# The middle bodies of a software-pipelined kernel written out instead of run as a loop of two bodies

### What is the reference?

```python
x = x + conv_ref(_gn(x), weight, A_w, se_w1, se_w2)   # group norm, 3x3 convolutions, sigmoid gate
#   w = weight * A_w
#   a = sigmoid(conv3x3(relu(conv3x3(x, se_w1)), se_w2));  out = conv3x3(x, w) * a
t = _to_tokens(x)                                     # 3136 tokens of 64 channels per image
t = t + attn_ref(_ln_t(t), W_qkv, W_out, b_out)       # linear attention, 4 heads of 32
#   k = softmax(k over tokens);  context = k^T v;  out = (q context) W_out + b_out
t = t + ffn_ref(_ln_t(t), router_w, w1, b1, w2, b2)   # 8 experts, the best 2 weighted per token
#   h = gelu(tokens @ w1[e] + b1[e]);  out = out + combine[:, e] * (h @ w2[e] + b2[e])
x = _from_tokens(t, x)
```

### Which lines change?

`pipeline` calls the body ten times with Python integers, on each of the five engines. No `Fori`, no register, no branch back is left; the tests for image 0 lose their type check. What is computed, the order of the work on each engine, the buffers and the semaphores stay as they are.

```diff
-def pipeline(eng, body):
-
-    for it in (-1, 0):
-        body(image(it + 1), image(it), image(it - 1))
-    with eng.Fori(0, B // 2 - 1) as r:
-        body(Img(r * 2 + 2, 0, r + 1), Img(r * 2 + 1, 1, r), Img(r * 2, 0, r))
-        body(Img(r * 2 + 3, 1, r + 1), Img(r * 2 + 2, 0, r + 1), Img(r * 2 + 1, 1, r))
-    for it in (B - 1, B):
+def pipeline(body):
+
+    for it in range(-1, B + 1):
         body(image(it + 1), image(it), image(it - 1))
...
-                if isinstance(c.n, int) and c.n == 0:
+                if c.n == 0:
...
-            pipeline(pe, body)
+            pipeline(body)
```

More of the change, by code:

```diff
@@ L413, in _ @@
             sp.dma_start(conv_all[:], conv_pack).then_inc(conv_loaded, 16)
-            pipeline(sp, body)
+            pipeline(body)
         @block.gpsimd
@@ L506, in body @@
                     store(m)
-            pipeline(pool, body)
+            pipeline(body)
         @block.scalar
@@ L514, in split_image @@
             def split_image(c, k):
-                act.wait_ge(xn_ready, k + 1 if isinstance(c.n, int) and c.n == 0 else c.n + NCK)
+                act.wait_ge(xn_ready, k + 1 if c.n == 0 else c.n + NCK)
                 wait(act, conv_mm, (c.n - 1) * NCK)
@@ L661, in body @@
                     act.wait_ge(w_ready, 1)
-            pipeline(act, body)
+            pipeline(body)
         @block.vector
@@ L781, in gn_stat @@
                 if k == 0:
-                    first = isinstance(c.n, int) and c.n == 0
+                    first = c.n == 0
                     dve.wait_ge(x_first if first else x_loaded[c.par], c.pair * 32 + 32)
-                if k == FIRST and isinstance(c.n, int) and c.n == 0:
+                if k == FIRST and c.n == 0:
                     dve.wait_ge(x_loaded[0], 32)
@@ L1034, in body @@
                 add_experts(m, 3)
-            pipeline(dve, body)
+            pipeline(body)
         @block.tensor
@@ L1121, in se_planes @@
             def se_planes(c, st):
-                if st == 0 and isinstance(c.n, int) and c.n == 0:
+                if st == 0 and c.n == 0:
                     pe.wait_ge(planes_ready, 1)
```

### Where does the old version spend its time?

How to read it: one execution, slowest core, us unless ns; L and a number is a source line. 1 busy time by engine, 2 the same in 40 slices (tenths; PEclk the granted TensorE clock), 3 DMA queues, 4 the chain that set the end, 5 groups by cost and what they waited for, 6 DMA issues and landing times.

```text
span 801.0 us, 19055 instructions
## 1 busy us (share of the span) xinstructions
PE 664.7 (83%) x7032; PEld 410.7 (51%) x7032; DVE 502.2 (63%) x1178; ACT 428.3 (53%) x763; POOL 242.7 (30%) x382
## 2 busy tenths in 40 slices
PE   0666695899889987999889986999889988994695
PEld 0444463555546554656546554656546555653342
DVE  6655265766677575765777565865777566455653
ACT  1234454666466546576466546676456556654442
POOL 0142524243252225143342235152343134112000
PEclk9985898899999998899999999999989998996798
DMA  6350204020510131120510141120511100100011
GB/s 176 87 124 1 44 24 105 1 45 2 128 37 13 39 89 44 41 45 4 126 41 12 34 93 39 42 44 6 124 42 22 24 7 1 42 2 0 16 26 41
DMA packets 6532, 36.70 MB, mean 46 GB/s; under 512 B 1248, under 2 KB 1824, under 8 KB 5536
## 3 DMA queue, kind: packets, MB, share of 16 engines
q1 hardware_dynamic: 5152, 28.96, 16.2%
q0 software_dynamic: 1280, 6.42, 3.4%
HBM read 21.19 MB, written 6.42 MB: 34 GB/s over the span
## 4 chain that ended last, share of the span: by engine, by line
PE 52%; DVE 22%; issue 10%; ACT 9%; POOL 4%; DMA 1%; DVEq 0%; ACTq 0%; SPq 0%; POOLq 0%
PE pz L1306 10%; PE py L1286 5%; PE pc L1286 5%; PE pt L1161 4%; PE pc L1149 4%; DVE ss L835 3%; DVE hg L985 3%; PE pc L1313 2%; ACT xc L551 2%; PE pb L1313 2%; PE pt L1076 2%; PE pz L1212 2%; ACT sq L552 2%; PE pt L1252 2%; PE pt L1138 2%
## 5 line engine op out<-in xcount | busy, mean ns | idle before, releaser
L612 ACT ACTIVATE hid<-pz 128x392 f32<-128x392 f32 x256 | 126.1, 499 | 118.0 <-PE pz L1306 116.9
L1306 PE MATMUL pz<-split,w 128*128 128x392 f16 x512 | 135.2, 347 | 33.6 <-DVE hg L985 25.8
L462 POOL TENSOR_TENSOR split_tok<-xln,split_tok 98x512 f16<-98x512 f32 x64 | 78.0, 1244 | 142.0 <-ACT split_tok L561 142.0
L985 DVE TENSOR_TENSOR hg<-pb,hid 128x392 f32<-128x392 f32 x128 | 72.2, 564 | 55.4 <-ACT hid L612 52.4
L443 POOL TENSOR_TENSOR xp<-xf,xp 64x784 f16<-64x784 f32 x30 | 48.1, 1634 | 146.3 <-ACT xp L519 146.3
L985 DVE TENSOR_TENSOR hg<-pc,hid 128x392 f32<-128x392 f32 x128 | 72.2, 564 | 30.7 <-ACT hid L612 29.3
L1306 PEld LDWEIGHTS pz<-split,w 128*128 128x128 f16 x512 | 37.3, 102 | 87.5 <-DVE hg L985 57.1
L1286 PE MATMUL pc<-hg,all 128*64 128x392 f32 x256 | 58.7, 539 | 9.8 <-DVE hg L985 9.8
L455 POOL TENSOR_TENSOR res<-res,cg 128x392 f32<-128x392 f32 x32 | 31.6, 1018 | 109.7 <-DVE cg L925 109.7
L580 ACT ACTIVATE expk<-pt 98x512 f32<-98x512 f32 x64 | 37.4, 597 | 46.1 <-PE pt L1161 46.1
L840 DVE TENSOR_TENSOR xln<-xc,root 98x504 f32<-98x504 f32 x64 | 48.9, 798 | 20.9 <-POOL root L482 20.3
(11 more groups left out here) (213 smaller groups left out, 1242.8 us busy)
## 6 DMA issues: line engine op xcount, KB each, us to landing
xf<-in_x SPq DMA_DIRECT2D x14, 784.0 KB, 8.2
res<-in_x SPq DMA_DIRECT2D x16, 392.0 KB, 10.7
out_y<-t POOLq DMA_DIRECT2D x16, 392.0 KB, 4.6
xs<-xp SPq DMA_DIRECT2D x8, 420.5 KB, 3.9
xs<-xp SPq DMA_DIRECT2D x8, 413.2 KB, 5.7
zsh<-zt SPq DMA_DIRECT2D x72, 12.7 KB
all<-in_pack SPq DMA_DIRECT2D x1, 907.5 KB, 10.4
xf<-in_x SPq DMA_DIRECT2D x2, 448.0 KB, 6.4
```

The lines of the kernel that those rows point to most:

```text
L462: g.tensor_tensor(split_tok[:, t, C:P], xln[:, t, :], split_tok[:, t, 0:C], ALU.subtract).then_inc(done, 1)
L612: s.activation(hid[j % 2][:], pz[j % 2][:, 0:CK], ACT.Gelu, scale=1.0 / (TS * WS)).then_inc(h_act, 1)
L985: v.tensor_tensor(hg[j % 4][:], pw[j % 2][:, 0:CK], hid[j % 2][:], ALU.mult).then_inc(hg_ready, 1)
L1306: last = mm(pz[j % 2][:, 0:CK], w1_16[:, part, p, :], split2[m.par][:, o:o + CK], start=(part == 0), stop=(part == 1))
```

### How long did it take before?

| | |
|---|---|
| time, median of 3 runs | 800.37 us (800.19 to 800.56) |
| the profiled execution, its own time | 802.63 us |
| its span in the trace | 801.0 us |
| mean granted TensorE clock | 0.938 |
| PE / PEld busy | 664.7 us (83%) / 410.7 us (51%) |
| DVE / ACT / POOL busy | 502.2 us (63%) / 428.3 us (53%) / 242.7 us (30%) |
| chain that ended last, by engine | PE 52%, DVE 22%, issue 10%, ACT 9%, POOL 4%, DMA 1% |
| instruction queues q8 and q14 | 60 and 40 packets, 0.98 and 0.33 MB |

### Faster or slower?

Faster: a run takes 1.1% less time than it did.

| | before | written out |
|---|---|---|
| time, median | 800.46 us (796.25 to 801.76, 6 runs) | 790.49 us (789.29 to 794.34, 6 runs) |
| ratio, 95% interval | 1 | 0.9893 (0.9873 to 0.9914) |
| the profiled execution, its own time | 802.63 us | 794.34 us |
| its span | 801.0 us | 792.6 us |
| mean granted TensorE clock | 0.938 | 0.938 |

The account below looks back on a forecast made before the run. TensorE was taken to bound the middle bodies, busy about nine tenths of the time. From 800.4 us, 4.9 for idle time at the branches and 1.0 for the clock were subtracted, giving 794.5 us, range 789.5 to 798.0 us.

Parts of the forecast that it names:

- TensorE idles 2.13 and 2.78 us at the branches, 4.9 us go: At the ends of the loop's first and second rounds, TensorE's idle time before the next body goes, saving 4.9 us.
- I count nothing for the waits on registers: In the group norm's chain, 1.0 us both written out and in the loop, so replacing register waits gains nothing.
- The clock may give 1 us more: At TensorE's first matmuls after both branches, most slowness stays; an estimated 1 us is gained for both together.
- Fetching fresh instructions all through stalls TensorE: In each of six middle bodies, one 2.5 us stall: 15 us paid, about 810 us; chance of slower 0.06.

### Why was the prediction right, and which of its terms was missing?

The kernel got faster for the reason given, the branch back, and the time forecast, 794.5 us with a range of 789.5 to 798.0 us, held the measured 790.49 us. The gain was larger than forecast, 10.0 us by the medians against 5.9 us.

The main cause is the pair of branches back at the end of the loop's first and second round: in the trace of the kernel before, TensorE's compare-and-branch there lasted 3.32 and 3.26 us, and 0.08 us behind the last round, where it is not taken. Over such a branch TensorE went from its last product to the next body's first matmuls in 3.71 and 3.65 us; written out it takes 0.82 us. That is 2.9 + 2.8 = 5.7 us. With the loop left on TensorE alone the kernel took 796.05 us, 5.6 us more than written out on all engines, and TensorE idled 3.16 and 3.17 us at the branches. An empty loop of two rounds put on TensorE at the same two places of the written-out kernel, a branch back to the instruction before it, cost nothing: 791.22 us in two runs, and the two branches lasted 0.23 and 0.35 us, hidden under the product. So it is not the branch itself but going back over a round of two bodies. Nor is it the work on registers at the loop's head, which falls into the 0.29 us from the branch's end to the next matmul, or the other engines' branches, as TensorE's took 3.62 us with only TensorE in the loop. That instructions are fetched again shows in the packets: the loop fetched five more on TensorE's instruction queue than the written-out program, and one of them starts about 1 us into each of the two long branches. It takes about 1 us; what fills the 1.3 us or so from its end to the branch's end is not shown.

The Trainium skill bears on both kinds of branch. "Runtime: NRT & Kernel Launch", section "Instruction fetch mechanics", says that instructions are prefetched in sequence and that a taken branch to a target outside the current window stalls until the target's page is fetched; the branches of 3.3 us and the extra packets agree. "Advanced Engine Details and Errata", section "Control Flow Timing", gives about 108 ns for a compare-and-branch. The trace differs: 76 to 83 ns where it is not taken, 228 and 349 ns back to the instruction before it, and 3.3 us over a round of two bodies.

Point by point:

- **"TensorE idles 2.13 and 2.78 us at the branches, 4.9 us go": right, but sized low.** The idle time understates the branch, which starts while the last product is still running: the first product ran at low clock, 1.58 us in place of 0.88, and the branch went on beneath it. From start to start the two branches are 5.7 us.
- **"I count nothing for the waits on registers": this step failed.** It was read from the group norm's chain on VectorE, which indeed takes the same with registers and with constants (3.05 and 3.02 us from its first copy to the scaling). But ahead of each body's last product three waits follow each other: the last of a root guess, then one for ACT and one for TensorE. There the chain of waits of the kernel before shows VectorE's queue at work between `root` and `hg`, and that of the written-out kernel doesn't. The timelines of DVE, with GpSimd's pair from that of POOL, before and then written out:

```profile
311.37 2.28 POOL L462 TENSOR_TENSOR split_tok<-xln,split_tok 98x512 f16<-98x512 f32 x2 [1.96 <-ACT split_tok L561]
312.89 0.79 DVE L848 TENSOR_SCALAR var<-ss 98x16 f32<-98x16 f32 x1
313.70 0.17 DVE L671 TENSOR_SCALAR rt<-var 98x16 int32<-98x16 int32 x1
313.92 0.17 DVE L672 TENSOR_SCALAR root<-rt 98x16 int32<-98x16 int32 x1
314.28 0.57 DVE L985 TENSOR_TENSOR hg<-pb,hid 128x392 f32<-128x392 f32 x1 [0.19 <-DVE root L672]
```

```profile
313.58 2.27 POOL L457 TENSOR_TENSOR split_tok<-xln,split_tok 98x512 f16<-98x512 f32 x2 [1.87 <-ACT split_tok L556]
315.19 0.69 DVE L843 TENSOR_SCALAR var<-ss 98x16 f32<-98x16 f32 x1
315.92 0.17 DVE L666 TENSOR_SCALAR rt<-var 98x16 int32<-98x16 int32 x1
316.12 0.17 DVE L667 TENSOR_SCALAR root<-rt 98x16 int32<-98x16 int32 x1
316.33 0.56 DVE L980 TENSOR_TENSOR hg<-pb,hid 128x392 f32<-128x392 f32 x1
```

  From `var` to `hg` it is 1.39 us with registers and 1.14 us with constants, and TensorE waits for it: 1.57 us against 1.32 us, in each of six bodies, 1.5 us. With VectorE alone in the loop the wait was 1.65 us, with TensorE alone 1.34 us, so it comes from VectorE's program. Only 0.15 us of the 0.25 stand where the three waits are, from the start of `root` to that of `hg` (0.36 against 0.21 us). The other 0.10 us are in `var` itself, 0.79 against 0.69 us: in both kernels it ends 0.03 us behind GpSimd's pair of instructions, and that pair ends later beside VectorE's chain in the kernel before. How VectorE's waits on registers bring that about is not shown.
- **"The clock may give 1 us more": 1.6 us, its cause open.** The six bodies lost 535.73 - 526.91 = 8.82 us, of which branches and waits are 7.2; the other 1.6 us are matmuls at low clock. Outside the loop the written-out kernel lost 0.4 us, and 8.4 us is the difference of the spans. Both profiled executions were slower than their kernel's median, by 2.2 us before and 3.9 us written out, and that is the way from 8.4 us to the medians' 10.0 us. A body's end is thin work for TensorE, which idles 1.3 to 1.7 us ahead of the last product, and where two bodies meet the granted clock sometimes falls to half, the lower of its two levels (1.2 GHz). In the seven profiles that happened at 14 of the 38 ends of middle bodies where TensorE did not go back a round, both places of the empty loop among them, and at or right behind the 4 of 4 where it did. Four are too few to say that the branch does it. By the interval of the ratio the gain is 6.9 to 10.2 us.
- **"Fetching fresh instructions all through stalls TensorE": this did not happen.** No written-out body has an unexplained idle time at a meeting, and fewer packets are fetched, 79 in place of 100.

What the prediction did not see is that VectorE's branch had been a second limit just behind TensorE's. In the kernel before, TensorE's first branch ran from 315.48 to 318.80 us and VectorE's from 317.09 to 320.19 us, where its loop's head starts, and VectorE's next `hg` followed at 321.14 us. With VectorE alone in the loop the kernel took 797.30 us, 6.8 us more than written out; with TensorE alone in it 5.6 us more; with all five engines in it 10.0 us more and not 12.4, as the two branches overlap. Of VectorE's 6.8 us the wait ahead of the last product is six times 0.33 us, or 2.0, and its branches delay TensorE by about 1.8 us each, as 1.96 us of waiting in place of 0.16 shows; that leaves 1 to 1.5 us, which the clock or chance may explain and no run settles. Adding ScalarE (ACT), GpSimd and SyncE to VectorE in the loop changed nothing (797.35 us): their branches, and ScalarE's two extra table loads of 1.28 us, fall where they have time to spare.

### What carries over to other kernels?

Look at the places where a loop on the chip branches back, on each engine: in this kernel an idle time with no releaser there, missing where the same steps meet inside the loop, was the price of the branch, and went when the loop was written out. Count it from the start of the last instruction before it to the start of the next, since slow work can hide under it, and read the length of the branch itself on the loop's line. All engines on or near the critical path have to be written out, since with TensorE or VectorE alone left in the loop only 3 to 5 us of the 10 came. Read a wait's price where waits stand back to back on a busy chain, not where a single one is hidden, and look whether another engine's instruction ends with one of that chain, as it takes a part of the difference.

### What did the runs show of the hardware?

- A branch back over a round of two bodies lasted 3.3 us in TensorE's queue (3.6 us with only TensorE in the loop) and made the next body 2.8 to 3.2 us later; VectorE stood idle 2.77 us over its own. One to the instruction before it lasted 0.23 and 0.35 us on TensorE and delayed nothing; one not taken, 0.08 us.
- A register as a wait's value cost nothing that shows on TensorE and nothing in VectorE's chain of single waits. Where three waits came together on VectorE it was 0.15 us, and with 0.10 us more in an instruction just ahead of them, which ends with one of GpSimd's, TensorE waited 0.25 us longer; 0.33 us when only VectorE was in the loop.
- A loop of one round left no work on registers behind: 14 instructions more than the written-out program, against 1691 for the loop of three rounds.
